# First token group of a ternary feed-forward layer: weight sums and low halves on VectorE instead of GpSimd, odd gate roundings on ScalarE, a second down tile, another order

## The edit

A second down tile (and gate scaling buffers at other places), so that down loads wait for the turning of the chunk before last. `turn_b`, and `low_inter` of the first group, go from GpSimd to VectorE. The gate rounding of odd chunks goes from VectorE to ScalarE. TensorE and ScalarE take the kinds in the order down, gate, up. VectorE's order becomes `product(m-1)`, `low_inter`, `quantize(m+2)`, `turn_b`, `turn_a(m+1)`; ScalarE's `scale_gate(m-1)`, `store_q(m+1)`, `round_q(m+2)`, `high_inter`. In the DMA-issuing queue the load of the odd chunk comes ahead of `store_wb`.

```diff
-        wq_down = view(region_q, 24, [D], F32)
+        wq_down = [view(region_q, 24, [D], F32), view(region_q, 44, [D], F32)]
-        gate_s = [view(region_q, 44 + 2 * i, [GRP], F32) for i in range(2)]
+        gate_s = [view(region_q, 48, [GRP], F32), view(region_w, 77, [GRP], F32)]
...
-            if not isinstance(p, int) or n >= 1:
-                eng.wait_ge(q_turned[2], n)
-            eng.dma_start(wq_down.rearrange("p (t i) -> p t i", t=KC)[:, :, 0:cols],
-                          wd_view[:, :, ds((p + h * NP - 1) * P + P, cols)]).then_inc(wq_loaded[4], 16)
+            if not isinstance(p, int) or n >= 2:
+                eng.wait_ge(q_turned[2], n - 1)
+            eng.dma_start(wq_down[h].rearrange("p (t i) -> p t i", t=KC)[:, :, 0:cols],
+                          wd_view[:, :, ds((p + h * NP - 1) * P + P, cols)]).then_inc(wq_loaded[4 + h], 16)
...
                 load_q(sp, p, 0, 2 * p)
                 store_wa(sp, p - 1, 0, 2 * p - 2)
+                load_q(sp, p, 1, 2 * p + 1)
                 store_wb(sp, p - 1)
-                load_q(sp, p, 1, 2 * p + 1)
                 store_wa(sp, p - 1, 1, 2 * p - 1)
...
-            turn_b(0)
-            with pool.Fori(0, NP // 2) as i:
-                for s in range(2):
-                    turn_b(2 * i + s + 1)
-                    low_inter(0, 2 * i + s, s)
-            low_inter(0, NP - 1, 0)
...
-            def turn_q(n, h, kinds=(0, 1, 2)):
+            def turn_q(n, h, p, kinds=(2, 0, 1)):
...
-            def round_q(n, h):
-                for kind in (1, 2):
+            def round_q(n, h, p):
+                for kind in ((1, 2), (1, 2, 0))[h]:
...
-            def store_q(n, h, p, kinds=(0, 1, 2)):
+            def store_q(n, h, p, kinds=(2, 0, 1)):
...
-            with act.Fori(0, 4) as i:
-                for c in range(4):
-                    m = 4 * i + c + 2
-                    store_q(m + 1, 1 - c % 2, 2 * i + (c + 3) // 2)
-                    round_q(m + 2, c % 2)
+            with act.Fori(1, 4) as i:
+                for c in range(1, 5):
+                    m = 4 * i + c
+                    scale_gate(m - 1, (c - 1) % 2)
+                    store_q(m + 1, (c + 1) % 2, 2 * i + (c + 1) // 2)
+                    round_q(m + 2, c % 2, 2 * i + c // 2 + 1)
                     if c % 2 == 0:
-                        high_inter(0, 2 * i + c // 2, c // 2)
-                    scale_gate(m, c % 2)
+                        high_inter(0, 2 * i + c // 2 - 1, (c // 2 - 1) % 2)
...
-                v.wait_ge(clipped[0], n + 1)
-                v.tensor_scalar(wq_gate[h], wq_gate[h], inv[:, 0:1], ROUND, ALU.mult, ALU.add).then_inc(rounded[0], 1)
+                if h == 0:
+                    v.wait_ge(clipped[0], n + 1)
+                    v.tensor_scalar(wq_gate[h], wq_gate[h], inv[:, 0:1], ROUND, ALU.mult, ALU.add)\
+                     .then_inc(rounded[0], 1)
+
+            def turn_b(p):
+                v.wait_ge(q_out[2], 2 * p + 2)
+                v.tensor_tensor(wd[:, 3], wd[:, 7], wd[:, 0], ALU.subtract).then_inc(wb_step, 1)
+                v.tensor_tensor(wd[:, 5], wd[:, 2], wd[:, 7], ALU.subtract).then_inc(wb_step, 1)
+                v.wait_ge(wb_step, 3 * p + 2)
+                v.tensor_tensor(wd[:, 4], wd[:, 5], wd[:, 0], ALU.add).then_inc(wb_step, 1)
+                v.wait_ge(wb_step, 3 * p + 3)
+                v.tensor_tensor(wd[:, 6], wd[:, 1], wd[:, 4], ALU.subtract).then_inc(wb_ready, 1)
+
+            def low_inter(u, s):
+                v.wait_ge(inter_high, u + 1)
+                v.tensor_tensor(at(iop[:, 1], u), st[s][:, 0:7], at(iop[:, 0], u), ALU.subtract).then_inc(inter_low, 1)
...
             with v.Fori(1, 4) as i:
                 for c in range(4):
                     m = 4 * i + c
+                    product(m - 1, (c - 1) % 2, 2 * i + (c - 1) // 2, (c - 1) // 2 % 2)
+                    if c % 2 == 1:
+                        low_inter(2 * i + (c - 3) // 2, (c - 3) // 2 % 2)
                     quantize(m + 2, c % 2, 2 * i + c // 2 + 1)
-                    product(m, c % 2, 2 * i + c // 2, c // 2)
-                    turn_a(m + 1, 1 - c % 2)
+                    if c % 2 == 0:
+                        turn_b(2 * i + c // 2)
+                    turn_a(m + 1, (c + 1) % 2)
```

More of the change, by code:

```diff
@@ L276, in build_program @@
         z_low = sem("z_low")
-        wq_loaded = [sem(f"wq_loaded{i}") for i in range(5)]
+        wq_loaded = [sem(f"wq_loaded{i}") for i in range(6)]
         clipped = [sem(f"clipped{i}") for i in range(3)]
         rounded = [sem(f"rounded{i}") for i in range(3)]
+        rounded_odd = sem("rounded_odd")
         zeroed = sem("zeroed")
@@ L515, in _ @@
             store_wa(sp, NP - 2, 0, IC - 4)
+            load_q(sp, NP - 1, 1, IC - 1, last=True)
             store_wb(sp, NP - 2)
-            load_q(sp, NP - 1, 1, IC - 1, last=True)
             store_wa(sp, NP - 2, 1, IC - 3)
@@ L614, in _ @@
             pool.memset(act_t[:, :, :, NTOK:ACT_COLS], 0.0).then_inc(consts_ready, 1)
[L617 to L624, removed]
             def low_inter(g, u, s):
@@ L849, in halves @@
                 return a.bitcast(F16).rearrange("p (k c two) -> p k c two", k=KC, two=2)[:, :, :, 0]
-            def turn_q(n, h, kinds=(0, 1, 2)):
+            def turn_q(n, h, p, kinds=(2, 0, 1)):
                 for kind in kinds:
-                    pe.wait_ge(rounded[kind], n + 1)
+                    pe.wait_ge(*((rounded[kind], n + 1) if kind else ((rounded[0], rounded_odd)[h], p + 1)))
                     if isinstance(n, int) and n < 2 and kind == 2:
@@ L859, in turn_q @@
                         pe.wait_ge(q_out[kind], n)
-                    src = halves((wq_gate[h], wq_up[h], wq_down)[kind])
+                    src = halves((wq_gate[h], wq_up[h], wq_down[h])[kind])
                     dst = q_bank(n, kind)
@@ L893, in _ @@
             linear(k - 3, 0)
-            turn_q(0, 0, (0, 1))
+            turn_q(0, 0, 0, (0, 1))
             linear_t(k - 4, 1)
-            turn_q(0, 0, (2,))
+            turn_q(0, 0, 0, (2,))
             linear(k - 2, 1)
@@ L899, in _ @@
             linear(k - 1, 0)
-            turn_q(1, 1, (0, 1))
+            turn_q(1, 1, 0, (0, 1))
             linear_t(k - 2, 1)
-            turn_q(1, 1, (2,))
+            turn_q(1, 1, 0, (2,))
             linear_opt(k, 1)
@@ L1001, in _ @@
             pe.wait_ge(z_low, NSLOT)
-            turn_q(2, 0)
+            turn_q(2, 0, 1)
             gate_up(1, 1)
             with loop(pe, 1, NP - 1) as i:
-                turn_q(2 * i + 1, 1)
+                turn_q(2 * i + 1, 1, i)
                 gate_up(2 * i, 0)
-                turn_q(2 * i + 2, 0)
+                turn_q(2 * i + 2, 0, i + 1)
                 gate_up(2 * i + 1, 1)
-            turn_q(IC - 1, 1)
+            turn_q(IC - 1, 1, NP - 1)
             gate_up(IC - 2, 0)
@@ L1164, in _ @@
             layer1(NPIECE // 2 - 1, False)
-            def round_q(n, h):
-                for kind in (1, 2):
+            def round_q(n, h, p):
+                for kind in ((1, 2), (1, 2, 0))[h]:
                     act.wait_ge(clipped[kind], n + 1)
-                    tile = (wq_gate[h], wq_up[h], wq_down)[kind]
-                    act.activation(tile, tile, ACT.Copy, bias=ROUND, scale=inv[:, kind:kind + 1])                       .then_inc(rounded[kind], 1)
-            def store_q(n, h, p, kinds=(0, 1, 2)):
+                    tile = (wq_gate[h], wq_up[h], wq_down[h])[kind]
+                    act.activation(tile, tile, ACT.Copy, bias=ROUND, scale=inv[:, kind:kind + 1])\
+                       .then_inc(rounded[kind] if kind else rounded_odd, 1)
+            def store_q(n, h, p, kinds=(2, 0, 1)):
                 for kind in kinds:
@@ L1244, in _ @@
             act.wait_ge(scales_ready, 1)
-            round_q(0, 0)
+            round_q(0, 0, 0)
             store_q(0, 0, 0, (0, 1))
@@ L1251, in _ @@
             high_z(k - 3)
-            round_q(1, 1)
+            round_q(1, 1, 0)
             copy_z(k - 1, 0)
@@ L1263, in _ @@
             high_z_opt(k + 2)
[L1264 to L1268, removed]
-            with act.Fori(0, 4) as i:
-                for c in range(4):
-                    m = 4 * i + c + 2
-                    store_q(m + 1, 1 - c % 2, 2 * i + (c + 3) // 2)
-                    round_q(m + 2, c % 2)
+            round_q(2, 0, 1)
+            for m in range(1, 5):
+                scale_gate(m - 1, (m - 1) % 2)
+                store_q(m + 1, (m + 1) % 2, (m + 1) // 2)
+                round_q(m + 2, m % 2, m // 2 + 1)
+                if m % 2 == 0:
+                    high_inter(0, m // 2 - 1, (m // 2 - 1) % 2)
+            with act.Fori(1, 4) as i:
[4 more added lines that the diff above has]
+                    round_q(m + 2, c % 2, 2 * i + c // 2 + 1)
                     if c % 2 == 0:
-                        high_inter(0, 2 * i + c // 2, c // 2)
-                    scale_gate(m, c % 2)
-            for m in range(18, IC):
```

(43 more changed lines are left out.)

## The computation

```python
def _bitlinear(x, w):
    scale = jnp.mean(jnp.abs(w))
    q = jnp.round(jnp.clip(w / (scale + EPS), -1.0, 1.0))
    deq = q * scale
    return x @ deq.T
gate = _bitlinear(hidden_states, w_gate)      # (4, 512, 1024) x (2752, 1024)
up = _bitlinear(hidden_states, w_up)
inter = gate * up
out = _bitlinear(inter, w_down)               # w_down: (1024, 2752)
```

## The kernel as it stood

| | |
|---|---|
| median of 3 runs | 1507.66 us (1502.7 to 1508.79) |
| profiled execution, its own time | 1503.33 us |
| its span in the trace | 1501.6 us |
| granted TensorE clock, mean | 0.975 |
| busy TensorE (PE) | 1385.3 us, 92% |
| busy VectorE (DVE) | 768.7 us, 51% |
| busy ScalarE (ACT) | 357.0 us, 24% |
| busy GpSimd (POOL) | 237.6 us, 16% |
| HBM read and written | 241.75 MB and 68.03 MB |

### Profiler output for the unedited kernel

One profiled execution on the slowest core, in us unless ns is written; L12 is line 12 of the kernel. 1 busy time (PEld: TensorE's weight loads), 2 busy tenths in 40 slices (PEclk: granted clock), 3 DMA queues, 4 the chain that ended last, 5 costly groups with the idle time before them and its releaser, 6 DMA issues.

```text
span 1501.6 us, 25702 instructions
## 1 busy us (share of the span) xinstructions
PE 1385.3 (92%) x9190; PEld 891.0 (59%) x9191; DVE 768.7 (51%) x1058; ACT 357.0 (24%) x393; POOL 237.6 (16%) x134
## 2 busy tenths in 40 slices
PE   4897999899999998878877999999999999999998
PEld 4883555444454444444343468885488874788843
DVE  5557444432345534787775625557245565355531
ACT  3341323200111134556553101112011120011100
POOL 3200000000000001433434002221012220022200
PEclk8997999999999998999999999999999999999999
DMA  8981888846775615778775554444454445643354
GB/s 213 323 257 53 265 302 296 301 142 243 297 308 204 255 43 188 261 261 276 252 264 187 218 201 153 153 159 186 177 192 147 148 164 185 230 147 147 137 211 133
DMA packets 97455, 310.66 MB, mean 207 GB/s; under 512 B 17360, under 2 KB 49360, under 8 KB 89584
## 3 DMA queue, kind: packets, MB, share of 16 engines
q1 hardware_dynamic: 82192, 254.23, 49.5%
q10 hardware_dynamic: 14176, 55.06, 9.7%
q0 software_dynamic: 1024, 0.53, 0.2%
HBM read 241.75 MB, written 68.03 MB: 206 GB/s over the span
## 4 chain that ended last, share of the span: by engine, by line
PE 68%; DVE 12%; issue 7%; ACT 5%; DMA 4%; SPq 2%; POOL 1%; DVEq 1%; POOLq 0%; ACTq 0%
PE pair L956 24%; PE pair L993 14%; PE pair L817 12%; PE pair L745 8%; PE pair L649 4%; DVE region_q L1617 2%; DMA region_q<-wb_scratch 2%; ACT region_q L1171 2%; DVE region_q L1625 2%; PE pair L752 1%; ACT region_w L1195 1%; PE pair L704 1%; PE pair L920 1%; PE pair L716 1%; DVE region_q L1628 1%
## 5 line engine op out<-in xcount | busy, mean ns | idle before, releaser
L956 PE MATMUL pair<-act_t,region_q 128*128 128x256 f16 x3696 | 404.1, 273 | 1.0 <-issue 1.0
L956 PEld LDWEIGHTS pair<-act_t,region_q 128*128 128x128 f16 x3696 | 361.6, 98 | 43.7 <-issue 1.3
L993 PE MATMUL pair<-region_q,region_w 128*128 128x512 f16 x1232 | 269.3, 381 | 6.3 <-DMA region_q<-wb_scratch 5.9
L628 POOL TENSOR_TENSOR region_w<-region_q,region_w 128x1792 f32 (+1 forms) x44 | 157.9, 3588 | 542.9 <-ACT region_w L1195 542.9
L993 PEld LDWEIGHTS pair<-region_q,region_w 128*128 128x128 f16 x1232 | 120.4, 98 | 154.1 <-DMA region_q<-wb_scratch 7.8
L817 PE MATMUL pair<-region_w,act_t 128*128 x816 | 179.0, 379 | 3.2 <-DVE region_q L1524 2.0
L745 PE MATMUL pair<-region_w,act_t 128*128 128x512 f16 x768 | 173.1, 379 | 0.0
L920 PE MATMUL pair<-act_t,region_q 128*128 128x512 f16 x704 | 164.6, 394 | 0.0
L817 PEld LDWEIGHTS pair<-region_w,act_t 128*128 x816 | 79.8, 98 | 96.2 <-issue 4.0
L745 PEld LDWEIGHTS pair<-region_w,act_t 128*128 (+1 forms) x768 | 75.2, 98 | 83.4 <-issue 0.6
L920 PEld LDWEIGHTS pair<-act_t,region_q 128*128 128x128 f16 x704 | 70.6, 102 | 84.9 <-issue 12.1
(11 more groups left out here) (182 smaller groups left out, 1092.0 us busy)
## 6 DMA issues: line engine op xcount, KB each, us to landing
region_q<-wa_scratch SPq DMA_DIRECT2D x33, 1792.0 KB, 7.3
region_q<-wb_scratch SPq DMA_DIRECT2D x28, 1408.0 KB, 6.0
region_q<-in_L_cond_weight SPq DMA_DIRECT2D x40, 512.0 KB, 5.1
w1t_scratch<-region_q ACTq DMA_DIRECT2D x40, 512.0 KB, 5.2
region_w<-w1t_scratch SPq DMA_DIRECT2D x5, 4096.0 KB, 17.4
wa_scratch<-region_q SPq DMA_DIRECT2D x22, 896.0 KB, 4.0
region_q<-in_x SPq DMA_DIRECT2D x64, 256.0 KB, 5.2
region_w<-in_L_ffn_w_gate SPq DMA_DIRECT2D x16, 688.0 KB, 7.6
```

Of the source, the lines that this page charges most:

```text
L628: pool.tensor_tensor(at(iop[:, 1], u), st[s][:, 0:7], at(iop[:, 0], u), ALU.subtract)\
L956: mm = pe.matmul(bank(s_bank, b)[:, (1 - h) * HALF:(2 - h) * HALF], ring_a[s][:, h, o_a, k], moving[a], start=(opens and h == 1 and k == 0 ...
L993: mm = pe.matmul(bank(s_bank, b), iop[:, a, p, o_a, tp * P:(tp + 1) * P], ring_b[r][:, p], start=(opens and p == 0 and a == 0), stop=(not ...
```

## Expected

The prediction took the VectorE-ScalarE round trip as the bound, with DMA the next limit. It summed 1.5 us on 19 or 20 chunks, 29 us, and 1 to 2 us of extras: 1507.7 - 30 = 1478 us, range 1465 to 1496.

## On the chip

Faster: a run takes 2.7% less time than it did.

| | before | changed |
|---|---|---|
| median of 4 runs | 1505.18 us (1498.14 to 1508.79) | 1464.02 us (1460.33 to 1468.17) |
| ratio to before, 95% interval | | 0.9733, 0.9686 to 0.978 |
| span of the profiled execution | 1501.6 us | 1461.7 us |
| first product of the first group to first product of the down stage | 239.5 us | 199.4 us |
| one pair of chunks, from a `gate_up` to the second next | 22.2 us | 17.7 us |

The last two rows are differences of start times in the traces; the pair is the median over the middle of the stage. The stage lost 40.1 us and the span 39.9 us, so the whole gain is there. Seven pairs in the middle bring 31.4 us, the last one, with the shorter final chunk, 6.2 us (26.2 to 20.0), and the way to the first down product 2.5 us. The first two pairs bring nothing in sum: the first became longer (19.0 to 22.8 us), the second shorter (21.8 to 18.0 us).

What follows compares the result with a forecast made beforehand.

Steps and rivals of the forecast that it cites:

- TensorE isn't the pace, the round trip is: First token group: a chunk takes about 11.1 us against TensorE's 8.9 us, because VectorE and ScalarE's round trip closes late.
- GpSimd's contention is some 5 us of VectorE per pair: First token group: moving GpSimd's work takes some 5 us of contention off VectorE, which then needs 15 to 16 us per pair.
- Landings will be late at times: First token group: DMA becomes the next limit, 0.97 busy at TensorE's pace, so a chunk takes 9.5 to 9.7 us.
- TensorE's own work is about 8.9 us: First token group: products and turning take TensorE 160.8 us over 18 chunks, about 8.9 us a chunk.
- The last sums end sooner: Last weight sums: ending sooner, together with earlier loads from the second down tile, saves 1 to 2 us more.
- also lets loads start earlier: Down loads: the second tile allows earlier starts, which with the sooner last weight sums saves 1 to 2 us.
- The other side: DMA already at its limit, VectorE's queue blocking clips: 0.5 us more per chunk, about 1518 us; chance of slower 0.05.
- the DMA term: First token group: late landings of loads make a chunk 9.5 to 9.7 us instead of 8.9 us.

## Looking back

### Why the direction was right and the size too small

**The main cause.** The kernel became 41 us faster (1505.18 to 1464.02 us, ratio 0.9733, interval 0.9686 to 0.978) because the round trip between VectorE and ScalarE in the first token group shrank from 22.2 to 17.7 us per pair of chunks, near the 16.5 us that TensorE itself needs (8.24 us a chunk where nothing waits). Taking GpSimd's work off GpSimd is 26.1 us of it by the run that put that work back alone (1490.08 us, pair 20.4 us). There three sums on VectorE, each about 0.9 us longer beside GpSimd, lay on the chain that ended last, and nothing waited for GpSimd's own results. But this gain needs the rest of the change. Moving the work to VectorE alone, with the old orders and one down tile, took 1581.4 us, 75 us slower than the kernel before. The parts can't be added: undone one at a time in the changed kernel, the move off GpSimd costs 26 us, the issue order of load and store 24 us, the second down tile 50 us, and the old orders of the engines together with the old odd rounding 65 us. Their sum is four times the gain.

**TensorE isn't the pace, the round trip is.** Right. The prediction read it from TensorE's idle time before the turning, 39.1 us over 18 chunks; 8.5 us over 18 chunks are left.

**GpSimd's contention is some 5 us of VectorE per pair, and VectorE then needs 15 to 16 us.** Right within 1 us. VectorE was busy 39.0 us of 50, so 17.3 us of a 22.2 us pair; now it is 40.5 of 50, so 14.3 us of 17.7. It took on four sums of 0.42 and a low half of 2.02 us and gave off a rounding of 0.75 us, net 2.9 us; so 17.3 + 2.9 - 14.3 = 5.9 us of contention went. The low half, bounded at 2.4 us, took 2.02 us. Not seen was that 5 us of contention on VectorE is not 5 us of the pair: with GpSimd's work back the pair grows by 2.7 us. Of the contention there, 2.3 us fall on the clips beside the low half, while the chain runs through TensorE's products. 3.4 us are on the chain (2.6 us at the sums, 0.8 us at the clips behind them). TensorE's turning and products, on the same chain, take 10.1 instead of 8.24 us, in a stretch of granted clock 0.92. Of these 5 us only 2.7 show, since another chain, shown below, holds the changed kernel at 17.7 us.

The run with GpSimd back also shows how it contends. A clip that came up at 660.42 us, inside GpSimd's low half (659.42, 3.58 us), made three clips take 4.58 us where they take 2.25 us, while the product that reads PSUM and one tile in SBUF ran in its usual 0.69 us under the same low half. The Trainium skill, page "SBUF — State Buffer", section "Who interferes with whom", says that in a two-port mode whichever of the two engines issues first holds the shared port pair for its whole instruction and blocks the other, that a VectorE instruction with two SBUF inputs contends with a GpSimd instruction that reads SBUF, and that with at most one SBUF input outside those modes there is no contention. The trace agrees: the sums, with two SBUF inputs, take 1.26 to 1.38 us instead of 0.42 us, the clips 2.33 us more, where 2.58 us of the low half were left, and that product nothing more. Whether the clips run in a two-port mode no run here shows.

**The failed step: "Landings will be late at times, so I expect 9.5 to 9.7 us a chunk, not 8.9".** A chunk takes 8.85 us. The share of 0.97 that the prediction worked out for DMA came true to the digit, but in the steady pairs no load was late. From 610 to 780 us of the changed kernel VectorE's clips, the first to need a load, had 0.1 us of idle time before them. What waited for DMA was ScalarE, 24.6 us in all, for the store of the down sums:

```profile
L1173 ACT ACTIVATE region_q<-pair 128x1024 f16<-128x1024 int16 x54 | 51.4, 1032 | 24.6 <-DMA wb_scratch<-region_q 24.6
...
L1605 DVE TENSOR_SCALAR region_q<-region_q,clip,nclip 128x1024 f32<-128x1024 f32 x51 | 38.5, 808 | 0.1
```

The higher share didn't make that store land later: its median was 5.1 us in the kernel before and 4.2 us in the changed one. With only half of each weight tile loaded (329 to 240 GB/s) the time was 1463.54 us and the pair again 17.7 us. Only the first pair pays: it takes 22.8 us, and with half of each load 19.9 us. There the last load goes out 3.4 us before the store of the down sums, instead of 5.7 us as in a later pair (693.66 and 699.37 us), and the store, issued at 589.43 us, takes 7.25 us to land. With half of each load it landed in 4.20 us. That is some 3 us once. The prediction added 0.6 to 0.8 us to 8.9 us for each of 19 or 20 chunks, some 14 us. Without this term the forecast of 30 us saved would have been about 44, beside 41 measured.

The Trainium skill, page "Perfetto Trace Analysis", section "Identifying the Most-Contended Engine", says to judge DMA by HBM utilization instead of occupancy, which it calls misleading with 16 engines. The run with half of each load agrees as far as it goes: bytes fell by 27%, the share by 10%, and the pair not at all.

**"TensorE's own work is about 8.9 us" was too much, and by luck near the chunk that came out.** It came from 160.8 us over 18 chunks, in stretches of granted clock 0.94 to 0.97. Where nothing waits, turning to turning is 8.24 us in the changed kernel (612.27 to 620.51 us), at 1.00. Some of the products before ran at a lower granted clock, and the average took them in. Two chunks of the kernel before:

```profile
676.55 7.07 PE L920 MATMUL pair<-act_t,region_q 128*128 128x512 f16 x32
...
687.21 8.76 PE L920 MATMUL pair<-act_t,region_q 128*128 128x512 f16 x32
```

A pair with such slow products took the same 22.2 us as one without, since TensorE's next wait was shorter by as much (1.42 us at 697.39 us). So the clock was no part of the pair's time before, and its return is no part of the gain shown here. Counted from 8.24 us, the changed kernel lies 0.6 us a chunk over TensorE's need, about the size of the term for late landings, but for another reason, the round trip: the changed kernel's chain of waits goes in a closed loop, start and us:

```profile
681.61 4.17 DMA wb_scratch<-region_q
...
688.53 3.03 ACT region_q L1157 x3
691.65 0.70 ACT region_w L1178
692.37 0.70 DVE region_q L1649
...
697.62 0.33 DVE region_q L1613
...
699.37 4.09 DMA wb_scratch<-region_q
```

The store of the down sums lets ScalarE take the next even down tile; then come rounding, gate scaling, product, clips and `turn_b` (L1613), and the next store goes out 17.76 us after the last. A second buffer for the down sums should cut this loop; that wasn't tried.

**The last sums end sooner, 1 to 2 us.** Right in kind, for the last sums: 2.5 us are saved between the last products of the stage and the first of the down stage, and 6.2 us in the last pair, where a pair in the middle saves 4.5 us.

**The second down tile "also lets loads start earlier", among the 1 to 2 us of extras.** Far too small. With one down tile the changed kernel takes 1514.4 us, slower than before (ratio 1.0051, interval 1.002 to 1.0082), and with the store of the down sums issued ahead of the odd chunk's load again 1488.27 us, 24 us over the changed kernel. The prediction doesn't name that order of issue at all. Both work through what stands behind what in the queue that issues the DMAs.

**The other side.** The prediction's way to a slower kernel, about 1518 us, had DMA at its limit already and VectorE's single queue blocking the clips behind a late ScalarE result. Neither occurred in the change: DMA went from 264 to 329 GB/s, and VectorE's waits at the product for ScalarE's gate result, with the clips behind them, became shorter (44.7 us in 200 us before, 22.1 us in 170 us after). Putting the work into VectorE's single queue can cost far more than that, by another way: with the work moved alone the kernel took 1581.4 us, and TensorE stood up to 10.9 us for loads held up behind a store that waited for VectorE. The second down tile and the issue order gave back 52 us of it (1529.33 us), and the new orders of the engines with the odd rounding on ScalarE 65 us.

**The range.** The median of 1464.02 us lies 1 us below 1465 to 1496 us, on the side of the DMA term. The four runs go from 1460.33 to 1468.17 us, so on which side of the edge the median fell is chance. The 11 us by which the gain was underestimated are not.

### What to carry to other kernels

Before moving work to an engine with free time, look at who waits for the moved operation and where it will stand in the new engine's queue: here the same move was worth 26 us with the right places and cost 75 us without them. In a queue that issues DMAs in order, a store that waits long belongs behind the loads that could go; here that was worth 24 us. A high busy share of DMA is no cost by itself: look for a DMA in the chain of waits, and ask whether its landing time changes with the load.

### What the runs showed of the hardware

- Two VectorE sums of 256 columns took 1.38 and 1.26 us beside GpSimd's sums of 1.2 to 1.3 us, and 0.42 us alone; each ended 0.3 us after the GpSimd sum beside it. Three clips that came up inside a 3.58 us low half took 4.58 us instead of 2.25 us.
- Halving the partitions of the loads took the bytes down by 27% in a stretch (329 to 240 GB/s) but the DMA share only from 0.97 to 0.87.
- 32 products took 7.07 us in the changed kernel and up to 8.69 us in a kernel where TensorE stood idle 2.9 us ahead of their turning, in a stretch of granted clock 0.86. In the kernel before, an idle time of 3.12 us was followed by products of 7.07 us, and one of 2.25 us by products of 8.76 us.
- The store of the down sums landed in 4.1 us at a DMA share of 0.97. It took 6.0 us at 0.70, in the kernel with one down tile, where the down load was issued 0.6 us ahead of it and the other store 0.6 us behind it. In the first pair of the changed kernel it took 7.25 us.
